# Making spectral filters in four 64x64 quadrants instead of one array with zero blocks

**Profile.** One profiled execution on the slowest core, in us unless ns is written; L12 is line 12 of the kernel. 1 busy time (PEld: TensorE's weight loads), 2 busy tenths in 40 slices (PEclk: granted clock), 3 DMA queues, 4 the chain that ended last, 5 costly groups with the idle time before them and its releaser, 6 DMA issues. The chain is left out here.

```text
span 1960.2 us, 41011 instructions; the slowest of 8 cores (1950.3 to 1960.2 us)
## 1 busy us (share of the span) xinstructions
PE 1735.3 (89%) x17578; PEld 1017.1 (52%) x17578; DVE 1170.2 (60%) x2354; ACT 1081.4 (55%) x1454; POOL 558.7 (29%) x429
## 2 busy tenths in 40 slices
PE   3999999999998399999999999987378997489998
PEld 1666676666665134333333333334214544489996
DVE  4677777777775367777777777741376642522332
ACT  1455555555554087778787878772104664533332
POOL 0044244344343333444444444430220101100000
PEclk9999999999999599999999999998658998578999
DMA  6322522423400101000000000000242300300002
GB/s 167 93 58 64 109 58 69 104 59 73 100 18 18 39 12 26 18 12 17 12 17 12 17 12 17 12 1 4 56 82 50 62 13 20 85 1 2 2 2 48
DMA packets 92173, 80.31 MB, mean 41 GB/s; under 512 B 71320, under 2 KB 74136, under 8 KB 90952
## 3 DMA queue, kind: packets, MB, share of 16 engines
q1 hardware_dynamic: 91988, 77.64, 17.4%
HBM read 61.79 MB, written 15.83 MB: 40 GB/s over the span
## 5 line engine op out<-in xcount | busy, mean ns | idle before, releaser
L1205 ACT ACTIVATE b_e<-b_scores,b_k 128x1024 f32<-128x1024 f32 x256 | 271.2, 1110 | 153.7 <-PE b_scores L1129 152.6
L1129 PE MATMUL b_scores<-b_qa,b_ka 64*128 64x512 f32 x1024 | 256.2, 619 | 2.3 <-DVE b_k L1271 2.3
L1214 ACT ACTIVATE b_e<-b_e 128x2048 f32<-128x2048 f32 x128 | 244.9, 1913 | 10.4
L1136 PE MATMUL b_attn<-b_e,b_xn 128*64 128x512 f32 x1024 | 247.9, 605 | 1.5 <-ACT b_e L1214 1.5
L2603 DVE COPY g_filt<-g_made 128x512 f32<-128x512 f32 x64 | 67.0, 1046 | 152.3 <-PE g_made L2559 152.3
L1002 POOL TENSOR_TENSOR b_st<-b_st,b_minus_half 128x8 f32<-128x8 f32 x64 | 105.0, 1641 | 179.8 <-DVE b_st L1239 179.8
L1136 PEld LDWEIGHTS b_attn<-b_e,b_xn 128*64 128x64 f32 x1024 | 62.1, 136 | 171.9 <-issue 127.9
L1129 PEld LDWEIGHTS b_scores<-b_qa,b_ka 64*128 64x128 f32 x1024 | 88.6, 187 | 110.1 <-issue 101.0
L2603 ACT COPY g_filt<-g_made 128x512 f32<-128x512 f32 x64 | 67.1, 1048 | 138.9 <-PE g_made L2559 138.9
L2559 PE MATMUL g_made<-w_psi,w_mats 128*128 128x128 f32 x1024 | 135.1, 289 | 0.0
L2210 DVE TENSOR_REDUCE c_top<-c_rows 128x1 f32<-128x512 f32 (+3 forms) x192 | 102.2, 555 | 52.4 <-PE c_rows L1880 33.5
(11 more groups left out here) (356 smaller groups left out, 3563.5 us busy)
## 6 DMA issues: line engine op xcount, KB each, us to landing
a_image<-xp_dram SPq DMA_DIRECT2D x64, 289.0 KB, 8.2
a_xs<-xc_dram SPq DMA_DIRECT2D x16, 512.0 KB, 6.5
a_xr<-x_dram SPq DMA_DIRECT2D x32, 256.0 KB, 9.5
x_scratch<-a_x SPq DMA_DIRECT2D x32, 256.0 KB, 2.9
b_x2in<-x_scratch SPq DMA_DIRECT2D x32, 256.0 KB, 2.6
bounce_scratch<-c_parts SPq DMA_DIRECT2D x8, 384.0 KB, 4.4
c_qs<-bounce_scratch SPq DMA_DIRECT2D x24, 128.0 KB, 5.1
f_m_in<-stu_m_dram SPq DMA_DIRECT2D x4, 560.0 KB
```

What stands on the lines that cost most here:

```text
L1129: t = pe.matmul(scores[:, kb % 2, h * HT:(h + 1) * HT], ka[rows, m % 2, kb * P:(kb + 1) * P], qa[rows, m % 2, :], start=True, stop=True)
L1136: t = pe.matmul(attn[h * C:(h + 1) * C, m % 2, :], xn[:, m % 3, token_block(kb), :], e2[:, kb % 4, h * HT:(h + 1) * HT], start=(kb == 0), ...
L1205: act.activation(e1[:, kb % 4], scores[:, kb % 2], ACT.Exp, bias=k2[:, m % 2, kb * 32:kb * 32 + 1]).then_inc(S["e1"], 1)
L1214: act.activation(e2[:, pair], e1[:, pair], ACT.Exp).then_inc(S["e2"], 2)
```

**Starting point.**

| | before |
|---|---|
| median of 3 runs | 1964.67 us |
| profiled execution | 1962.04 us |
| its span, slowest core | 1960.2 us |
| TensorE busy, share of the span | 1735.3 us, 89% |
| VectorE, ScalarE busy | 60%, 55% |
| making of the filters, TensorE busy, recorded passes | 135.1 us, 1024 |
| evictions of the filters, VectorE and ScalarE | 67.0 and 67.1 us, 64 each |

**Computes.**

```python
def _stu_conv(phi, u, n):
    b, sl, d = u.shape
    sgn = jnp.where(jnp.arange(sl) % 2 == 0, 1.0, -1.0).astype(u.dtype)
    sgn3 = sgn[None, :, None]
    Vf = jnp.fft.rfft(phi, n=n, axis=0)
    Uf_p = jnp.fft.rfft(u, n=n, axis=1)
    Uf_m = jnp.fft.rfft(u * sgn3, n=n, axis=1)
    U_plus = jnp.fft.irfft(Vf[None, :, :, None] * Uf_p[:, :, None, :], n=n, axis=1)[:, :sl]
    U_minus = jnp.fft.irfft(Vf[None, :, :, None] * Uf_m[:, :, None, :], n=n, axis=1)[:, :sl]
    U_minus = U_minus * sgn[None, :, None, None]
    return (U_plus, U_minus)

out = jnp.einsum('btkd,k,kde->bte', U_plus, s, Mpp)
out = out + jnp.einsum('btkd,k,kde->bte', U_minus, s, Mpm)
...
return _compute_spectral(u, sigma, phi, Mpp, Mpm) + _compute_ar_u(Mu, u)
```

**Modification.** Odd frequencies get their real and imaginary halves exchanged, both in the transform of the filters and in that of the samples (tables prepared on the host). The matrices in `mats` are plain 64x64 blocks, in partitions 0 to 63 and again in 64 to 127, and the clearing of the zero blocks goes. A make is now four matmuls with 64x64 weights and 64 columns, in the order of array quadrants (rows 0-63 to columns 0-63), (64-127 to 64-127), (0-63 to 64-127), (64-127 to 0-63): the first two make the even frequencies, the last two the odd ones, which come out in exchanged halves. Even and odd frequencies lie in PSUM banks of their own; VectorE evicts the even banks and ScalarE the odd ones, with 512 elements a copy as before but at twice the stride over the frequencies. A part is 8 output channels (it was 4), there are two pairs of banks, and the multiplies of a group are spread over all its 8 parts.

```diff
@@ -2387,7 +2387,7 @@
         m_loaded = [sem(f"m_loaded{k}") for k in range(2)]
         u_loaded = [sem(f"u_loaded{k}") for k in range(OWN)]
         dft_loaded = sem("dft_loaded")
-        S = {n: sem(n) for n in "cleared empty quarter root top exp pieces doubled minus spectrum taken dft0 dft1 taken0 taken1".split()}
+        S = {n: sem(n) for n in "cleared quarter root top exp pieces doubled minus spectrum taken dft0 dft1 taken0 taken1".split()}
         loads = [(alt.ap(), "stu_alt"), (sigma.ap(), "stu_sigma"), (logits.ap(), "stu_logits"),
                  (covers.ap(), "stu_covers"), (basis.ap(), "stu_basis"), (phis[:, :, 0:SPECTRAL], "stu_phi"),
                  (phis[:, :, 2 * SPECTRAL:ROWS_F], "stu_taps")]
@@ -2455,7 +2455,7 @@
             for i in range(NBLK):
                 act.wait_ge(S["spectrum"], i + 1)
                 act.copy(psi_top[:, i:i + 1], spectra[i % 2][0:ROWS_F, NF:NF + 1])
-                act.copy(psi[:, :, i, :], spectra[i % 2][:, 0:NF].rearrange("p (g f) -> p g f", f=FG)).then_inc(S["taken"], 1)
+                act.copy(psi[:, :, :, i, :], spectra[i % 2][:, 0:NF].rearrange("p (g f r) -> p g r f", f=FG // 2, r=2)).then_inc(S["taken"], 1)
             for b in range(OWN):
                 for h in range(2):
 
@@ -2469,12 +2469,11 @@
 
                 act.wait_ge(S["pieces"], piece + 1)
                 e = slice(piece * EP, (piece + 1) * EP)
-                act.copy(mats[C:P, e, C:P], mats[0:C, e, 0:C]).then_inc(S["doubled"], 1)
+                act.copy(mats[C:P, e], mats[0:C, e]).then_inc(S["doubled"], 1)
 
         @block.vector
         def _(dve):
             chain = Chain(dve, dve_chain)
-            dve.memset(mats.ap(), 0.0).then_inc(S["empty"], 1)
             dve.wait_ge(consts, 16 * len(loads))
             dve.tensor_scalar(phis[:, :, SPECTRAL:2 * SPECTRAL], phis[:, :, 0:SPECTRAL], alt[:, 0:1], None, ALU.mult)\
                 .then_inc(S["minus"], 1)
@@ -2504,11 +2503,10 @@
             chain.link(dve.tensor_scalar(ws.ap(), st[:, 7], one[:, 0:1], None, ALU.mult))
 
 
-            dve.wait_ge(S["empty"], 1)
             for piece in range(PIECES):
                 k = piece % 2
                 dve.wait_ge(m_loaded[k], 16 * (piece // 2 + 1))
-                dst = mats[0:C, piece * EP:(piece + 1) * EP, 0:C]
+                dst = mats[0:C, piece * EP:(piece + 1) * EP]
                 for i in range(SETS):
                     src = m_in[:, k, i, :].rearrange("p (e d) -> p e d", d=C)
                     if i == 0:
@@ -2525,44 +2523,48 @@
 
 
 
-    EQ = 4
-    QUADS = C // EQ
-    BANKS = 3
+    EQ = 8
+    PARTS = C // EQ
+    BANKS = 2
     with ExitStack() as ctx:
         sems = ctx.enter_context(Semaphores(nc))
 
         def sem(name):
             return sems.new(f"g_{name}")
 
-        made = [ctx.enter_context(nc.psum_tensor(f"g_made{k}", [P, EQ, NBLK, FG], F32)) for k in range(BANKS)]
+        made = [[ctx.enter_context(nc.psum_tensor(f"g_made{k}{par}", [P, EQ, NBLK, FG // 2], F32)) for par in range(2)] for k in range(BANKS)]
         prod = [ctx.enter_context(nc.psum_tensor(f"g_prod{k}", [P, FG // 2, 2, NBLK * OWN], F32)) for k in range(2)]
         top = ctx.enter_context(nc.psum_tensor("g_top", [C, C, NBLK], F32))
 
         filt = [ctx.enter_context(nc.sbuf_tensor(f"g_filt{k}", [P, NBLK, FG, C], F32)) for k in range(2)]
         filt_top = ctx.enter_context(nc.sbuf_tensor("g_filt_top", [C, NBLK, C], F32))
-        S = {n: sem(n) for n in "made0 made1 taken0 taken1 top top_taken prod written".split()}
+        S = {n: sem(n) for n in "made taken0 taken1 top top_taken prod written".split()}
         block = ctx.enter_context(nc.Block())
 
         @block.tensor
         def _(pe):
             for e in range(C):
-                t = pe.matmul(top[:, e, :], mats[0:C, e, 0:C], psi_top.ap(), start=True, stop=True)
+                t = pe.matmul(top[:, e, :], mats[0:C, e, :], psi_top.ap(), start=True, stop=True)
             t.then_inc(S["top"], 1)
 
             def make(g, q):
-                n = g * QUADS + q
+                n = g * PARTS + q
                 if n >= BANKS:
 
-                    before = n - BANKS
-                    pe.wait_ge(S[f"taken{before % 2}"], before // 2 + 1)
+                    for par in range(2):
+                        pe.wait_ge(S[f"taken{par}"], n - BANKS + 1)
                 for x in range(EQ):
-                    t = pe.matmul(made[n % BANKS][:, x], mats[:, q * EQ + x, :], psi[:, g], start=True, stop=True)
-                t.then_inc(S[f"made{n % 2}"], 1)
+                    for par in range(2):
+                        for part in range(2):
+                            rows, to = slice(part * C, (part + 1) * C), (part + par) % 2 * C
+                            t = pe.matmul(made[n % BANKS][par][to:to + C, x], mats[rows, q * EQ + x, :], psi[rows, g, par],
+                                          start=True, stop=True)
+                t.then_inc(S["made"], 1)
 
             def multiply(g, pair):
                 if pair == 0:
                     for k in range(2):
-                        pe.wait_ge(S[f"taken{k}"], (g + 1) * QUADS // 2)
+                        pe.wait_ge(S[f"taken{k}"], (g + 1) * PARTS)
                     if g >= 2:
                         pe.wait_ge(S["written"], g - 1)
                 for i in range(NBLK):
@@ -2583,31 +2585,30 @@
                 if pair == FG // 2 - 1:
                     t.then_inc(S["prod"], 1)
 
-            for q in range(QUADS):
+            for q in range(PARTS):
                 make(0, q)
             for g in range(NFG):
-                for q in range(QUADS):
+                for q in range(PARTS):
                     if g + 1 < NFG:
                         make(g + 1, q)
-                    if q >= QUADS - FG // 2:
-                        multiply(g, q - (QUADS - FG // 2))
-
-        def take(eng, copy, k):
+                    multiply(g, q)
+
+        def take(eng, copy, par):
             for g in range(NFG):
-                for q in range(k, QUADS, 2):
-                    n = g * QUADS + q
-                    eng.wait_ge(S[f"made{k}"], n // 2 + 1)
-                    if q == k and g >= 2:
+                for q in range(PARTS):
+                    n = g * PARTS + q
+                    eng.wait_ge(S["made"], n + 1)
+                    if q == 0 and g >= 2:
 
                         eng.wait_ge(S["prod"], g - 1)
-                    copy(filt[g % 2][:, :, :, q * EQ:(q + 1) * EQ].rearrange("p i f x -> p x (i f)"),
-                         made[n % BANKS].ap().rearrange("p x i f -> p x (i f)")).then_inc(S[f"taken{k}"], 1)
-                if k == 0 and g == 0:
+                    copy(filt[g % 2][:, :, par:FG:2, q * EQ:(q + 1) * EQ].rearrange("p i f x -> p x i f"),
+                         made[n % BANKS][par].ap()).then_inc(S[f"taken{par}"], 1)
+                if par == 0 and g == 0:
                     eng.wait_ge(S["top"], 1)
                     copy(filt_top.ap().rearrange("p i e -> p e i"), top.ap()).then_inc(S["top_taken"], 1)
-                if k == 1 and g:
+                if par == 1 and g:
                     write(eng, copy, g - 1)
-            if k == 1:
+            if par == 1:
                 write(eng, copy, NFG - 1)
 
         def write(eng, copy, g):
@@ -2741,8 +2742,8 @@
             return ctx.enter_context(nc.sbuf_tensor("w_" + name, shape, dt))
 
         active = sb("active", [P, NBLK])
-        mats = sb("mats", [P, C, P])
-        psi = sb("psi", [P, NFG, NBLK, FG])
+        mats = sb("mats", [P, C, C])
+        psi = sb("psi", [P, NFG, 2, NBLK, FG // 2])
         psi_top = sb("psi_top", [ROWS_F, NBLK])
         spec = sb("spec", [P, NF, 2, NBLK, OWN])
         product = sb("product", [P, 2, NF // 2, NBLK * OWN])
@@ -2870,8 +2871,9 @@
     re, im, top = np.cos(theta), -np.sin(theta), (-1.0) ** tau
     im_top = im.copy()
     im_top[:, 0] = top
-    out["stu_dft"] = np.stack([re, im_top], 1)
-    own = np.concatenate([re, -im, top[:, None]], 1)
+    odd = freq % 2 == 1
+    out["stu_dft"] = np.stack([np.where(odd, -im, re), np.where(odd, re, im_top)], 1)
+    own = np.concatenate([re, np.where(odd, im, -im), top[:, None]], 1)
     late = np.append(np.tile((-1.0) ** freq, 2), 1.0)
     out["stu_basis"] = np.stack([own, own * late], 1)
     at = 2 * np.pi * ((freq[:, None] * (BLK + tau)[None, :]) % (2 * BLK)) / (2 * BLK)
```

**Forecast.** TensorE was taken to bound the convolution stage. Making, about 138 us at full clock, would cost about 108 us at 26 ns a pass, a saving of 30; 27 us were taken off, giving 1938 us, range 1900 to 1985.

**Outcome.** New time over old: 0.9899, so faster.

| | before | after |
|---|---|---|
| median | 1964.84 us (13 runs) | 1942.89 us (13 runs) |
| ratio, 95% interval | | 0.9899 (0.9877 to 0.9922) |
| span of the profiled execution, slowest core | 1960.2 us | 1939.1 us |
| making of the filters, TensorE busy (passes) | 135.1 us (1024) | 83.8 us (4096) |
| evictions of the filters, VectorE, ScalarE | 67.0, 67.1 us | 84.5, 84.8 us |

The kernel is 1% faster: 22 us by the medians, 21 us by the spans of the profiled executions. The medians are over all 13 runs; the ratio leaves out two runs of the kernel before and four of the kernel after, 2031 to 2158 us, in which cores ran at a lower clock.

What follows compares the result with a forecast made beforehand.

Steps and rivals of the forecast that it cites:

- TensorE's own work sets the stage's end: Convolution stage, steady part: TensorE is busy throughout and sets the end; VectorE and ScalarE, under half busy, wait for it.
- The price of a pass, 26 ns, taken from the multiplies left alone at the end: Making of filters: 4096 small passes at 26 ns cost about 108 us instead of about 138, a saving of 30.
- overlapping loads: Making of filters: if weight loads of different row halves overlap too, 60 us or more come off.
- No idle time of TensorE in the sum: Convolution stage: the saving was counted from the price of making passes alone, with no TensorE waiting added.
- The evictions keep their 1.05 us: Filter copies out of PSUM: number and size unchanged, 1.05 us each, hidden behind TensorE.
- The dropped clearing of the matrices is worth nearly nothing: Dropping the 6.9 us clearing gains almost nothing, because ScalarE's long run of spectrum copies starts on a later DMA.
- The strongest way to the other side: Making: quadrant passes follow each other at about 55 ns at full clock, making 225 us, kernel 2050 us; slower given 0.13.

**Why the time came out where it did.**

**What the change saved.** The main cause of the 21 us is that four 64x64 quadrants work at once. The makes of eight output channels for one group took 2.16 us as sixteen 128x128 passes and take 1.09 us as sixty-four 64x64 passes, and the making's busy time fell from 135.1 to 83.8 us. The trace alone could not say whether this needs the four quadrants in turn. With the same matmuls ordered eight in a row in one quadrant the kernel took 2255 us, slower than before, with TensorE at 1.2 GHz throughout the stage. At that clock the sixty-four passes take 5.9 us in a row and 1.92 us in turn, and the sixteen 128x128 passes took 4.0 us. The Trainium skill, page "TensorEngine Tiling (Array Packing)", section "Key Properties", says that different tiles can load weights and multiply in parallel; 1.92 against 5.9 us at one clock agrees.

**What took half of it back.** TensorE now asks for instructions faster than they come. There are four times as many making passes, each with a weight load, and the stage's instruction packets went from 8 to 16 in 60 us. After about 128 passes, 256 instructions, TensorE stands still for up to 1.1 us and goes on 1.2 to 1.5 us after a packet's transfer has ended, 42 times and 25.4 us in all on the profiled core (20 to 25 us on the eight cores). Halving the number of making passes at the same streamed columns took all of these gaps away and 40 us off the kernel; nearly doubling the columns at the same number of passes added 40 us of busy time and only 9 us to the kernel. Cutting the copies out of PSUM from 1.34 to 0.75 us in six of eight groups left the gaps and the time as they were.

**The steps of the prediction.** It forecast 1938 us, 27 us faster, against 1942.89, about 22 faster. The direction and the stage were right; that TensorE's own work sets the stage's end held only in part. That the number came within 5 us is luck: two errors of 20 to 30 us nearly cancel.

- *The price of a pass, 26 ns, taken from the multiplies left alone at the end: wrong in size.* A pass in quadrants took 17.0 ns at full clock, and 83.8 us for 4096 passes are 20.5 ns over the whole stage. Making fell by 51 us, not by the 27 to 30 forecast. The forecast named overlapping loads only as an extra, worth 60 us or more; that came nearer. The 26 ns was itself misread: a window counts every instruction that reaches into it, and 76 passes of some 0.2 us each in 2 us count both edges. The 256 multiplies left alone at the end after the change took 7.64 us, 30 ns each.
- *No idle time of TensorE in the sum: wrong.* The forecast gave no reason why the engine would stay busy with four times as many making passes. 29 us of idle came up, 25 of them at packets of instructions and about 4 at evictions.
- *The evictions keep their 1.05 us: wrong in size, right in effect.* They take 1.33 us. VectorE and ScalarE now copy the two banks of a part at the same time, where before their copies overlapped by at most two fifths. The doubled stride alone does not lengthen them: the one copy on each core that VectorE made for the most part alone took 1.00 to 1.01 us. They are hidden behind TensorE but for those 4 us.
- *The dropped clearing of the matrices is worth nearly nothing: right.* The first make starts at 1733.2 us instead of 1732.8, as a mean over the eight cores.
- *The strongest way to the other side, passes that wait for each other at about 55 ns at full clock and a kernel of 2050 us: did not happen,* but it is real. Ordered eight in a row in one quadrant the same matmuls took 92 ns each at half clock, and the kernel 2255 us. The count behind the 55 ns, 134 passes in 15 us, takes in a few of the first makes; the 128 passes of the top frequency alone took 13.79 us, 108 ns each at half clock.

On the two profiled cores a part of the difference is clock: the steady piece of the stage had a mean granted clock of 0.96 over 173.4 us before and of 0.99 over 161.5 us after. Taken as lost time, 0.04 x 173.4 against 0.01 x 161.5, that is worth some 5 us, an estimate. It is a matter of which cores were the slowest: over all eight cores the stage had a mean clock of 0.96 in both kernels, and its mean length fell from 201.5 to 180.6 us.

**What to carry to other kernels.**

Where a matmul multiplies blocks of zeros, try to split it over quadrants of the array and issue the quadrants in turn; here the wrong order cost more than the smaller work saved. Before counting the gain, divide the time that is left by the new number of passes. Here TensorE went on after a gap every 3.3 to 4.1 us, mostly 3.7, with 128 passes in between, about 29 ns for a weight load with its matmul; a stream of passes with a mean below that only made gaps. Then fewer and wider matmuls pay, and work added to each pass can be nearly free: of 40 us added, some 30 vanished in the gaps.

**What the hardware showed beyond that.**

- A pair of load and matmul on 64x64 float32 weights with 64 columns runs at 17.0 ns over four quadrants in turn at 2.4 GHz and at 30.0 ns at 1.2 GHz; with 128 columns it took 28 ns where all were made (64 in 1.81 us, the last of each part narrower) and 32.3 ns with half as many makes.
- The making in one quadrant at a time never left 1.2 GHz, while the quadrants in turn, after the same matmuls for the top frequency at 1.2 GHz, had a mean clock of 0.91 over their first 15.7 us and 0.99 in the steady piece of the stage on the profiled core, and of 0.92 to 0.98 over the stage on all cores. TensorE is shown as fully busy in the slow case: busy time in the records does not tell which clock is granted. What kept the clock there stays open.
- The same 512 elements out of PSUM cost 1.05 us on either engine before, with the two engines' copies overlapping by at most two fifths, and 1.30 to 1.47 us after, with both at work for at least nine tenths of a copy. The doubled stride is not enough to explain it: the last copy of VectorE for the first group, which began late, took 1.01 us with the same stride. Whether copies at the old stride would slow each other as much, no run here shows.

```profile
1749.65 1.32 DVE L2604 COPY g_filt<-g_made 128x512 f32<-128x512 f32 x1 [1.14 <-PE g_made L2560]
1751.70 1.01 DVE L2604 COPY g_filt<-g_made 128x512 f32<-128x512 f32 x1
```
